# Other PSUM banks for the transposes at the end of a batch

### What does this kernel compute?

```python
# L0: 16 heads of 32, layer norm on x, then an MLP (512 -> 2048 -> 512, gelu)
q = layer_norm(x) @ q_w + q_b ; k = ctx @ k_w + k_b ; v = ctx @ v_w + v_b
x = x + softmax(q k^T / sqrt(32)) v @ cproj_w + cproj_b ; x = x + mlp(layer_norm(x))
# L1: one head of 512
x = x + alpha * softmax((x w_q^T)(ctx w_k^T)^T / sqrt(512)) (ctx w_v^T) w_o^T
# L2: 32 heads of 16 on 8 key/value heads, mask added, layer norm behind the residual
x = layer_norm(x + softmax(q k^T / 4 + mask) v @ Wo + bo)
# L3: 16 heads of 32, layer norm on the context
x = x + tanh(gate) * softmax(q k^T / sqrt(32)) v @ Wo^T
```

### What was edited?

The instructions and their order on each engine stay. Five of the items get another bank: `x0` goes from bank 0 to 2, `x1` from 2 to 0, `BT3` from 0 to 2, `c0` from 2 to 1, `c1` from 1 to 2. `V0` and `V1` stay in bank 1. Since only `x1` now goes into the bank of the query and key products, the wait for the last eviction of that bank (`dve_e`) moves from before `x0` to before `x1`; a last body without next tokens has no such wait any more.

```diff
     T_BANK = {("y", 0): 2, ("y", 1): 1, ("BT", 0): 2, ("O", 0): 1, ("BT", 1): 2, ("O", 1): 1, ("BT", 2): 2,
-              ("V", 0): 1, ("x", 0): B_QK, ("x", 1): 2, ("V", 1): 1, ("BT", 3): B_QK, ("c", 0): 2, ("c", 1): 1}
+              ("V", 0): 1, ("x", 0): 2, ("x", 1): B_QK, ("V", 1): 1, ("BT", 3): 2, ("c", 0): 1, ("c", 1): 2}
...
-        def turn(v, u, kind, src, n=None):
+        def turn(v, u, kind, src, n=None, projected=None):
 
             for t in range(TT):
+                if t == 1 and projected:
+                    pe.wait_ge(*projected)
                 if n is not None:
                     ready(kind, n, t)
                 bank_free(v, u, (kind, t))
...
-            if F:
-
-                pe.wait_ge(sem["dve_e"], vf * STEPS + STEPS)
             if N:
-                turn(v, u, "x", xsrc, vf + 1)
+                turn(v, u, "x", xsrc, vf + 1, (sem["dve_e"], vf * STEPS + STEPS))
             if F:
                 bank_free(v, u, ("V", 1))
                 token_product("V", 1, cT, wv, NK)
```

### What does the profiler show before the change?

One profiled execution on the slowest core, in us unless ns is written; L12 is line 12 of the kernel. 1 busy time (PEld: TensorE's weight loads), 2 busy tenths in 40 slices (PEclk: granted clock), 3 DMA queues, 4 the chain that ended last, 5 costly groups with the idle time before them and its releaser, 6 DMA issues. The chain is left out here.

```text
span 1906.6 us, 34870 instructions
## 1 busy us (share of the span) xinstructions
PE 1732.1 (91%) x11889; PEld 1410.3 (74%) x11889; DVE 1053.6 (55%) x2930; ACT 958.3 (50%) x2488; POOL 289.3 (15%) x256
## 2 busy tenths in 40 slices
PE   4999999989999999699967899999998489999997
PEld 3778777778888888479956777777776377787885
DVE  5666666653422221134435778888876366666654
ACT  3666665563222222123225777777775156656563
POOL 3111111331321210000010001111012411111100
PEclk9999999999999999899977999999998699999999
DMA  6555555543101010313335234443431455555542
GB/s 201 161 156 155 163 158 166 172 166 115 67 1 66 0 45 0 132 67 121 110 107 146 69 94 103 108 111 76 95 79 50 158 168 160 166 155 165 163 142 83
DMA packets 129183, 220.20 MB, mean 115 GB/s; under 512 B 12397, under 2 KB 47690, under 8 KB 129098
## 3 DMA queue, kind: packets, MB, share of 16 engines
q1 hardware_dynamic: 129098, 219.09, 38.0%
HBM read 153.96 MB, written 65.08 MB: 115 GB/s over the span
## 5 line engine op out<-in xcount | busy, mean ns | idle before, releaser
L533 ACT ACTIVATE l_Pb<-ps,l_negmax 128x256 f32<-128x256 f32 x512 | 235.6, 473 | 205.4 <-DVE l_negmax L663 205.4
L640 DVE COPY l_PTb<-ps 128x512 f32<-128x512 f32 x256 | 176.4, 689 | 264.6 <-PE ps L879 264.2
L879 PEld LDWEIGHTS ps<-ident,l_Pb 128*128 128x128 f32 x2048 | 222.5, 142 | 104.8 <-issue 91.7
L879 PE MATMUL ps<-ident,l_Pb 128*128 128x128 f32 x2048 | 282.8, 282 | 1.3 <-ACT l_PTb L518 1.1
L530 ACT ACTIVATE l_Pb<-l_Pb,l_negmax 128x256 f32<-128x256 f32 x512 | 218.6, 497 | 94.2 <-DVE l_negmax L658 93.7
L829 PE MATMUL ps<-l_xT,l_wq 128*128 128x256 f32 x1152 | 215.4, 308 | 20.4 <-DVE l_E L719 6.4
L829 PEld LDWEIGHTS ps<-l_xT,l_wq 128*128 128x128 f32 x1152 | 165.9, 197 | 33.9 <-DVE l_E L719 13.0
L658 DVE CUSTOM_DVE_ANT_0 l_Pb<-ps,l_maskN 128x256 f32<-128x256 f32 x512 | 187.1, 420 | 1.0 <-issue 0.9
L1255 PE MATMUL ps<-mlp_w,mlp_gT 128*128 128x512 f32 x768 | 185.9, 391 | 0.0
L1238 PE MATMUL ps<-mlp_xT,mlp_w 128*128 128x512 f32 x768 | 183.6, 390 | 0.0
L518 ACT ACTIVATE l_PTb<-ps 128x512 f32<-128x512 f32 x256 | 151.6, 592 | 59.3 <-PE ps L879 57.1
(11 more groups left out here) (169 smaller groups left out, 2408.5 us busy)
## 6 DMA issues: line engine op xcount, KB each, us to landing
split<-l_E SPq DMA_DIRECT2D x64, 512.0 KB, 2.7
l_st<-split SPq DMA_DIRECT2D x128, 256.0 KB
l_cin<-in_ctx SPq DMA_DIRECT2D x32, 512.0 KB, 5.1
l_st<-split SPq DMA_DIRECT2D x128, 128.0 KB
hidden<-l_xo SPq DMA_DIRECT2D x24, 512.0 KB, 3.1
l_xin<-hidden SPq DMA_DIRECT2D x24, 512.0 KB, 4.2
l_xres<-hidden SPq DMA_DIRECT2D x24, 512.0 KB, 4.6
l_qst<-split SPq DMA_DIRECT2D x96, 128.0 KB
```

The lines of the kernel that those rows point to most:

```text
L533: last = nc.scalar.activation(Pb[:, t, h], ps[:, B_A + t, (h % 2) * S:(h % 2 + 1) * S], ACT.Exp, bias=negmax[:, t, h:h + 1], accum_out=sum ...
L640: nc.vector.tensor_copy(PTb[:, sp_[1] % 2, 1, 2 * p:2 * p + 2, :], ps[:, B_PT + 1, :].rearrange("p (h s) -> p h s", h=2)).then_inc(sem["dv ...
L879: last = nc.tensor.transpose(ps[:, B_PT + kt, hh * S + t * P:hh * S + (t + 1) * P], Pb[:, t, 2 * p + hh, kt * P:(kt + 1) * P], ident[:])
```

### How long did it take before?

| what | value |
|---|---|
| time, median of 3 runs | 1910.78 us (1910.48 to 1911.17) |
| the profiled execution: its own time, its span | 1908.39 us, 1906.6 us |
| PE busy | 1732.1 us (91%), 11889 matmuls |
| PEld, DVE, ACT, POOL busy | 1410.3, 1053.6, 958.3, 289.3 us |
| granted TensorE clock, mean | 0.965 |
| PE busy in 0 to 477 us (L0 attention in it) | 428.63 us |
| PE busy in 953 to 1430 us (L2 in it) | 426.26 us |
| PE busy in 1430 to 1906 us (L3 in it) | 418.09 us |

### What was predicted before the run?

The prediction took TensorE as the bound, with short waits for VectorE at batch ends. Its terms, 14 x 0.56 + 7 x 0.5 = 11.3 us, gave 1921.5 us, between 1917 and 1925.

### What happened to the run time?

Run time went up by 0.63%.

| | kernel before | kernel after |
|---|---|---|
| time, median | 1910.63 us (1909.66 to 1911.17, 4 runs) | 1921.69 us (1920.5 to 1926.18, 4 runs) |
| profiled execution: its own time, its span | 1908.39 us, 1906.6 us | 1926.18 us, 1924.0 us |
| granted TensorE clock of that execution | 0.965 | 0.959 |
| granted clock, mean of L2's stretch, 1000 to 1480 us | 0.96 | 0.94 |

The change makes the kernel slower: ratio 1.0063, 95% interval 1.0045 to 1.008. The profiled execution is the slowest of the four, so its span overstates the loss (17.4 us against 11.1 us by the medians).

A forecast was written before the change was run, and what follows sets the result against it.

The forecast's parts named there:

- What bounds the kernel: Layers of many heads: TensorE is the bound, nearly without gaps, stopped at batch ends only by short waits for VectorE.
- c1 late by 0.56 us in L0 and L3: L0 and L3 batch ends: c0 waits for V1's eviction, c1 for BT3's; transposes end 0.56 us later, 14 times.
- c1 late by 0.5 us in L2: L2 batch ends: c1 waits for the eviction ending at 1210.08 instead of loading at 1209.6; 0.5 us late, 7 times.
- What the change removes is worth nothing.: L2 batch ends: x0 loses its 0.66 us wait, but the value product still waits for V0's eviction; nothing gained.
- The sum: Whole kernel: 14 x 0.56 + 7 x 0.5 = 11.3 us slower, about 1921.5 us.
- The rival: L2: earlier x0 gains 0.66 us 7 times, ScalarE waits absorb later c; 1906 us; faster by over 0.2%: chance 0.03.

### Why was the prediction right, and what it missed?

The main cause of the loss is that the turn of the next context, c, moved behind two evictions that it used to run beside, and the next batch's query product stands behind it in TensorE's order. (c0 and c1 are the halves of c; x0 and x1 those of the next x; V0 and V1 those of the value product; BT3 is the last turn of head outputs; VectorE evicts each from its bank.) In L0 and L3 this costs 0.53 and 0.48 us a batch; with the change made in these two layers alone the kernel took 1917.98 us against 1910.54, +7.4 us of the 11.1 us (14.2 us when it was measured again).

The rest is in L2: a direct wait of the same kind and, behind the earlier x0, a lower TensorE clock, which the prediction did not have.

- **What bounds the kernel.** The prediction had TensorE as the bound, with short waits for VectorE at the end of a batch, and nothing behind them to take up a delay. That held: the 0.51 us that an L0 batch end took longer between the last value product (V1) and the next query product shows again as 0.53 us in the length of the batch. The waits for ScalarE further on took up nothing: those before the turns of the head outputs come to 21.2 us in 30 times in both kernels.

- **c1 late by 0.56 us in L0 and L3.** Forecast 14 x 0.56 = 7.8 us, measured +7.4 us (4.4 to 8.0 us by the interval). The mechanism is that of the forecast: the first half of c waits for V1's eviction, the second for that of the last head outputs, BT3. With only c0 and c1 exchanged, the kernel lost 2.4 us, 0.2 us a batch; the remaining 0.3 us come when BT3 shares the bank of c1. A small part came back that the forecast did not count: before, the query product's loads came 0.22 us after the last load of c1, in the kernel after 0.14 us (198.62 - 198.48), and with c0 and c1 exchanged the gap is gone.

- **c1 late by 0.5 us in L2.** Forecast 7 x 0.5 = 3.5 us. At full clock a batch was 0.48 us longer, as forecast (57.1 against 56.62 us, with the wait back before x0), but the first two batches only by 0.2 and 0.3 us, which makes some 2.9 us at full clock. The new banks alone in L2 took 1911.55 us against 1909.71, +1.8 us, about half of the forecast. Why the rest does not reach the end is not settled. Both intervals are about as wide as the effect (1.0001 to 1.002 here), and some batches run at a low clock in either kernel; in such a batch c0's transposes take longer themselves, so that the wait for BT3's eviction can vanish behind them, as in the execution after. At a low clock a batch takes 58.1 us there and 57.9 us with the old banks in L2 (the kernel with L0 and L3 changed), so 0.2 us more and not 0.48. That this makes up the rest is argued, not shown.

- **"What the change removes is worth nothing."** This is the step that failed. The forecast put the removal of x0's wait in L2 at nothing, as only the next wait would grow. The order was read rightly: x0 did start without its wait of 0.66 us, and the value product did wait longer for V0's bank (0.87 us in place of 0.33). The 1206.48 that the forecast names for V0's eviction is the start of the value product; the eviction ends at 1206.14 + 0.28 = 1206.42, which changes nothing in the argument. But the early x0 costs time, through TensorE's clock. At the end of an L2 batch TensorE has idle pieces of 0.66 us before the turn of x, 0.33 us before the value product and 0.57 us before the last head outputs. With the early x0 there is a pause of 0.31 us in the weight loads inside the turn of x, 0.87 us before the value product and 0.57 us as before, and the clock falls to 1.2 GHz around the turn of c in 18 of 21 batch ends, against 8 of 35 without it. It stays there for some 3.4 us, and such a batch takes 57.9 to 58.1 us in place of 57.1 us. The whole change took +11.1 and +14.2 us, and +6.7 us when only that wait was put back. In L2 alone the price was smaller: +3.3 us with the early x0 and +1.8 us without, and the intervals of these two overlap (1.0008 to 1.0028, 1.0001 to 1.002), while the mean clock of the runs was 0.9615 against 0.9644. So the effect on the clock is shown; its price, 4.4 or 7.5 us in the whole change and 1.5 us in L2 alone by the medians, 3 to 5 us by the length of L2 in the single traces, is not settled.

- **The sum.** 1921.5 us was forecast, 1921.69 us measured (1923.91 us the second time). It fits closely partly by luck: the forecast counted 11.3 us of direct waits, the runs show about 7.4 + 1.8 = 9.2 us of them, and the clock, which had no term, made up the difference. The parts measured alone, 7.4 and 3.3 us, add up to 10.7 us, which is the first result, but 3.5 us short of the second. The two results of the whole change overlap in their intervals (1.0045 to 1.008, 1.0057 to 1.0084), so the 3.5 us may be the spread of the runs; whether they are stays open.

- **The rival** had the early x0 bring L2's chain forward by 0.66 us seven times. No trace shows that: the value product starts when VectorE has evicted V0, and that eviction starts 1.79 us after the one of the query product with the early x0 as without it.

The profiled execution lost more than the median, 17.4 us. About 2 us of it are from the start of L3: from the turn of x to that of c it took 11.2 us there, 9.2 us in the kernel before, and between 9.1 and 10.9 us in the other kernels. Another 8 us are L2, whose seven batch ends were all low: 345.4 us from the first turn of c to the seventh, against 337.3 us before.

The Trainium skill, "TensorE: Matmul & The Clock Gate", section "A second HAM failure mode: psum-queue depth-cycling", describes a kernel that cycles through PSUM banks and whose short idle pieces between groups of matmuls are frequent enough that the clock swings between its two levels. The traces here agree: from the third batch end of L2 on, no idle piece of TensorE there is longer than 0.87 us, and the clock went from 1.00 to 0.55 and back.

### What carries over to other kernels?

When items in a fixed order are dealt out to a few banks, write down for each item which eviction it has to wait for and when that one ends, and give the bank that comes free last to the item that needs it last. A tile that can be written beside an eviction should not be moved into the bank that is being evicted. A wait that is taken from in front of a stretch which another wait ends anyway moves the idle time, and does not remove it. Look at the granted clock behind the new place of the gap before calling that harmless.

### What did the runs show that was not expected?

Where TensorE's idle time lies mattered, and not only how much there is. The cleanest pair are the whole change and the whole change with the wait put back before x0. In both, the same work of TensorE takes 5.36 us from the last part of V0's product to the turn of c (1210.81 to 1216.17, and 1206.44 to 1211.80), so it is idle for as long in one as in the other (in the kernel before it takes 5.15 us, 1203.98 to 1209.13). With the late x0 the pieces are 0.65, 0.32 and 0.57 us; with the early one they are 0.87 and 0.57 us, with the pause of 0.31 us in the weight loads of x ahead of them. The clock was low at two batch ends of seven with the late x0, at seven and five of seven with the early one. A single long piece did not do it: before the head outputs in the middle of an L2 batch TensorE stands idle for 1.13 us in both kernels (at 1223.62 in the kernel before), and the clock is 1.00 around it. What exactly the chip reacts to, the place of the pieces, how they follow each other or something else, was not separated. Two of seven batch ends kept the full clock in the second trace of the whole change, in spite of the early x0.

The runs of one kernel differ as much as most of the effects looked for: 1906.58 to 1913.81 us over 31 runs of the kernel before, with clocks of 0.961 to 0.967. Since the low batch ends come and go from one execution to the next, one trace is not enough to price them. The mean clock over 6 to 12 runs told the kernels apart.
